# Attention probabilities turned in 32 x 32 squares by VectorE in 56 of 64 blocks of a recurrence and transformer kernel

## The chip, the cores and the metric

One core of a Trainium2 chip runs the whole program. The metric is the device time of one execution in microseconds; less is better. The profiler records one execution; its span runs from the first to the last instruction of the core.

## The reference

`x` is 64 sequences x 64 steps x 512 features, `cond` is 64 x 512, everything in 32-bit floats. Cut to what is computed:

```python
y = x + gru(cond, x)                      # hidden state starts as cond, 64 steps, D = 512
ada = cond @ ada_w + ada_b                # shift1, scale1, gate1, shift2, scale2, gate2
x1 = ln(y) * (1 + scale1) + shift1
q, k, v = split(x1 @ qkv_w + qkv_b)       # 16 heads of 128
p = softmax(q @ k.T / sqrt(128))          # 64 x 64 for each sequence and head
z = y + gate1 * ((p @ v) @ out_w + out_b)
x2 = ln(z) * (1 + scale2) + shift2
z = z + gate2 * (gelu(x2 @ ffn_w1 + ffn_b1) @ ffn_w2 + ffn_b2)
out = y + z
```

The change touches only how the probabilities `p` come to stand transposed (keys in the partitions) for the product with the values.

## The kernel before, in words

The program has two parts. `recurrence` (0 to about 716 us) runs the GRU. `transformer` (line 670) does the rest in four groups of 16 sequences (1024 tokens, eight tiles of 128). Each group is an attention stage of about 375 us and a feed-forward stage of about 207 us.

Large products are made from a high and a low half of each operand: `product` (line 1341) issues 12 matmuls of 128x512 into one PSUM bank, and this is a unit. Units are P (a head's queries or keys, evicted by ScalarE, line 1176), V (values, added to their bias by VectorE, line 1252), O (output projection, added into `y` by VectorE, line 1297), Fp and Fo (feed-forward). All units share three banks `ps_u`: a unit waits until the unit three before it has been evicted (`wait_bank`, line 953).

Attention goes through eight half visits of a group (`HALVES`), each a quarter of the heads for half of the tiles, and each half visit has two blocks (mm = 0 and 1), so there are 16 blocks in a group and 64 in all. A block is two tiles (four sequences) and four heads. Its steps, written out by the generator `attention` (line 738), are

- `pv` of the block before (line 1420), 64 small matmuls into `ps_pv`;
- `score` of this block (line 1396), 32 small matmuls into `ps_s`; VectorE takes the row maxima and subtracts them into `soft` (lines 1257, 1260);
- `lower`: ScalarE and VectorE take the halves of the attention output of the block before (lines 1214, 1278);
- `soft`: ScalarE's exponential (line 1197), VectorE's sum, reciprocal and product (lines 1266 to 1270), in place in `soft`;
- four P units for the next half visit, two V units of this block and two O units of the block before, with side work between them: `split` steps (a chunk of weights loaded by SP is cut in two halves, by ScalarE at line 1164 and VectorE at line 1243), and in the half visit i = 6 the second layer norm of four tiles (`ln_slots`, line 712: gate, norm, scale, lturn with shift, halve);
- `turn`: after the third P unit TensorE makes four transposes of 128x128 from `soft` into `ps_pt` (line 1418), and ScalarE copies them into `pT` (line 1202). `pT` is read by `pv` at the start of the next block. In the last half visit (i = 7), which has no P units ahead, the turn comes after the two V units.

The order of `steps` is one list; every engine walks it and takes what is its own, in order, so the list sets each engine's queue. `mix` (line 723) puts one slot of each side list after each unit. SP walks the same list and loads the chunk of weights three splits ahead once VectorE has finished with the buffer (`load_chunk`, line 1030). Semaphore counts stand by a step's number among those of its kind (`place`).

Of the kernel before, what the change touches and what calls it, by code (L numbers as in the profile page):

```python
# [669 lines left out]
def transformer(nc, qkv_w, qkv_b, out_w, out_b, ffn_w1, ffn_w2, ffn_b2, res_dram, gate_dram, adaT,  # L670
# [52 lines left out]
    def mix(units, *sides):  # L723

        sides = [list(s) for s in sides]
        for n, u in enumerate(units):
            yield u
            for s in sides:
                if s:
                    yield from s.pop(0)  # L730
        for s in sides:
            for slot in s:
                yield from slot

    def split(g, name, *parts):
        return [[("split", g, name, p)] for p in parts]

    def attention(g):
        prev = None
        for i, (v, hf) in enumerate(HALVES):  # L740
            new = i == 0 or HALVES[i - 1][0] != v
            for mm in range(2):
                m = 2 * hf + mm
# [21 lines left out]
                if i == 6 and mm == 1:  # L765
                    late = [[]] * 3 + split(g, ("V", 4), 0, 1)
                if i == 7:
                    late = [[]] + split(g, ("F1", 0), mm)
                ln = ln_slots(g, 2, [2 * mm, 2 * mm + 1]) if i == 6 else []
                if ahead:  # L770
                    yield from mix(ahead[:3], ln[:3], side)
                    yield ("turn", g, v, m)
                    yield from mix(ahead[3:] + values + outs, ln[3:], late)
                else:
                    for slot in side:
                        yield from slot
                    yield from values
                    yield ("turn", g, v, m)
                    yield from mix(outs, late)
# [93 lines left out]
    split_steps = [st for st in steps if st[0] == "split"]  # L873

    def ln_n(st):
        return place[("norm", *st[1:])]
# [19 lines left out]
    with ctx:  # L896
# [6 lines left out]
        def sem(name):  # L903
            return ctx.enter_context(nc.semaphore(name))
# [31 lines left out]
        s_max, s_less, s_exp, s_sum, s_rec, s_prob = (sem(f"s_{n}") for n in ("max", "less", "exp", "sum", "rec", "prob"))  # L936
        s_pT, s_at_hi, s_at_lo = sem("s_pT"), sem("s_at_hi"), sem("s_at_lo")
        s_hid_lo = sem("s_hid_lo")
# [10 lines left out]
        def wait(eng, s, value):  # L949
            if value > 0:  # L950
                eng.wait_ge(s, value)
# [203 lines left out]
        def _(act):  # L1155
            for st in steps:
# [37 lines left out]
                elif what == "soft":  # L1194
                    n = place[st]
                    act.wait_ge(s_less, n + 1)
                    nc.scalar.activation(soft[:], soft[:], ACT.Exp, scale=SCALE).then_inc(s_exp, 1)
                elif what == "turn":
                    n = place[st]
                    act.wait_ge(s_turned, n + 1)  # L1200
                    wait(act, s_head, n)
                    nc.scalar.copy(pT[:], ps_pt[:]).then_inc(s_pT, 1)
                elif what == "lower":
# [31 lines left out]
        def _(dve):  # L1235
            for st in steps:
# [16 lines left out]
                elif what == "score":  # L1253
# [4 lines left out]
                    dve.wait_ge(s_max, n + 1)  # L1258
                    wait(dve, s_turned, n)
                    nc.vector.tensor_tensor(soft[:].rearrange("p (x t) -> p x t", t=T), scores,  # L1260
                                            row_max[:].unsqueeze(2).broadcast_to([P, 8, T]), ALU.subtract).then_inc(s_less, 1)
                elif what == "soft":
# [7 lines left out]
                    nc.vector.tensor_tensor(probs, probs, row_rec[:].unsqueeze(2).broadcast_to([P, 8, T]), ALU.mult)\  # L1270
                        .then_inc(s_prob, 1)
                elif what == "lower":
                    _, _, q, m = st
# [66 lines left out]
        def _(pe):  # L1340
# [10 lines left out]
            for st in steps:  # L1351
# [44 lines left out]
                elif what == "score":  # L1396
# [15 lines left out]
                    last.then_inc(s_score, 1)  # L1412
                elif what == "turn":
                    n = place[st]
                    pe.wait_ge(s_prob, n + 1)
                    wait(pe, s_pT, n)
                    for x in range(4):
                        last = nc.tensor.transpose(ps_pt[:, x * P:(x + 1) * P], soft[:, x * P:(x + 1) * P], ident[:])  # L1418
                    last.then_inc(s_turned, 1)
                elif what == "pv":  # L1420
                    _, _, q, m = st
                    n = place[st]
                    pe.wait_ge(s_pT, n + 1)
                    pe.wait_ge(s_dve_took, taken["DVE"][place[("V", g, q, 2 * m + 1)]])
# [48 lines left out]
```

## Time and profile before

| | |
|---|---|
| median of three runs | 3020.37 us (3020.03 to 3021.91) |
| the profiled execution | 3021.72 us |
| its span | 3019.9 us |
| mean granted TensorE clock | 0.997 of full |
| instructions | 49529 |

PE is TensorE's matmul row, PEld its loading of weights, DVE VectorE, ACT ScalarE, POOL GpSimd. A matmul's end is modelled and neighbours overlap, so the times between starts say more of its pace than durations do. A unit of 12 matmuls takes about 2.72 us from start to start.

### The profile page before, as it was taken

Reading aid. Unit: us, or ns where it says so; the run is one execution under the profiler, and the core shown is the slowest. Engines: PE = TensorE matmul, PEld = TensorE weight load, DVE = VectorE, ACT = ScalarE, POOL = GpSimd, SP = SyncE. Lnnn points to the kernel's source line nnn. Section 1 sums busy time; section 2 is a strip of 40 time slices with the busy share of each in tenths; the row PEclk is TensorE's granted clock in tenths of the full one; section 3 lists DMA queues with packets and bytes.
Section 4 is the critical chain, followed back from the end, with each engine's and each line's share of the span. In section 5 each row is a group of like instructions: output and inputs, shape, how many; then the busy total and the mean of one; then the engine's idle time right before and its main releaser. Section 6 shows DMA issues by size and latency. Waiting matters only on the chain.

```text
span 3019.9 us, 49529 instructions
## 1 busy us (share of the span) xinstructions
PE 2980.0 (99%) x20625; PEld 2370.1 (78%) x20625; DVE 1356.4 (45%) x2125; ACT 1044.7 (35%) x1808; POOL 497.0 (16%) x683
## 2 busy tenths in 40 slices
PE   8999999998999999999999999999999999999999
PEld 5766767667888888878888887888888878888887
DVE  3444444443343563543446536334464363344632
ACT  4344344343222343332223433322343342233432
POOL 2232333320000220220002204000121040002202
PEclk9999999999999999999999999999999999999999
DMA  5311111122111232321212224112133141122321
GB/s 159 99 43 42 45 44 40 44 65 86 38 60 61 85 109 78 111 75 52 64 64 81 98 80 141 43 46 74 60 102 105 49 136 46 50 76 76 112 70 63
DMA packets 158722, 224.38 MB, mean 74 GB/s; under 512 B 15148, under 2 KB 89924, under 8 KB 158500
## 3 DMA queue, kind: packets, MB, share of 16 engines
q1 hardware_dynamic: 158500, 221.22, 23.5%
q8 instruction: 163, 2.67, 0.4%
q14 instruction: 59, 0.48, 0.1%
HBM read 195.67 MB, written 25.43 MB: 73 GB/s over the span
## 4 chain that ended last, share of the span: by engine, by line
PE 44%; issue 27%; POOL 4%; DMA 1%; DVE 1%; SPq 0%; ACT 0%; POOLq 0%; DVEq 0%; ACTq 0%
PE ps_u L1347 39%; PE ps_s L1409 2%; PE ps_pv L1435 2%; POOL y L1149 1%; PE ps_pt L1418 1%; POOL y L1123 1%; DMA gt<-gate_dram 1%; POOL y L1152 0%; POOL y L1126 0%; POOL xr L1143 0%; DMA res_dram<-xr 0%; POOL rstd L1137 0%; PE ps_ln L1444 0%; DVE shared_lo L1243 0%; POOL veps L1133 0%
## 5 line engine op out<-in xcount | busy, mean ns | idle before, releaser
L1347 PE MATMUL ps_u<-xnT_hi,shared_hi 128*128 128x512 f32 x2048 | 698.5, 398 | 4.0 <-PEq L73 4.0
L1347 PE MATMUL ps_u<-xnT_lo,shared_hi 128*128 128x512 f32 x1280 | 500.2, 391 | 0.0
L1347 PEld LDWEIGHTS ps_u<-xnT_hi,shared_hi 128*128 128x128 f32 x2048 | 385.8, 188 | 86.6 <-issue 4.4
L1347 PE MATMUL ps_u<-shared_lo,xnT_hi 128*128 128x512 f32 x1024 | 319.4, 393 | 1.4 <-DVE shared_lo L1243 1.4
L1347 PE MATMUL ps_u<-xnT_hi,shared_lo 128*128 128x512 f32 x768 | 284.6, 391 | 0.0
L1347 PEld LDWEIGHTS ps_u<-xnT_lo,shared_hi 128*128 128x128 f32 x1280 | 241.3, 189 | 47.2
L1123 POOL TENSOR_TENSOR y<-y,gt 128x512 f32<-128x512 f32 x32 | 45.0, 1407 | 1371.6 <-DVE y L1297 1370.7
L1214 ACT CAST at_hi<-ps_pv 128x512 fp32r<-128x512 f32 x128 | 68.7, 589 | 546.7 <-PE ps_pv L1435 546.7
L1297 DVE TENSOR_TENSOR y<-ps_u,y 128x512 f32<-128x512 f32 x192 | 131.9, 688 | 229.9 <-PE ps_u L1347 229.9
L1347 PE MATMUL ps_u<-wo_hi,at_hi 128*128 128x512 f32 x576 | 224.8, 390 | 1.8 <-issue 1.8
L1347 PE MATMUL ps_u<-wo_lo,at_hi 128*128 128x512 f32 x576 | 224.2, 389 | 0.0
L1347 PE MATMUL ps_u<-wo_hi,at_lo 128*128 128x512 f32 x576 | 224.1, 389 | 0.0
L1347 PEld LDWEIGHTS ps_u<-shared_lo,xnT_hi 128*128 128x128 f32 x1024 | 189.3, 188 | 43.8 <-issue 5.7
L1192 ACT ACTIVATE v<-ps_u,columns 128x512 f32<-128x512 f32 x128 | 88.3, 690 | 334.6 <-PE ps_u L1347 334.6
L1347 PE MATMUL ps_u<-shared_lo,xnT_lo 128*128 128x512 f32 x512 | 199.7, 390 | 0.0
L1252 DVE TENSOR_TENSOR v<-ps_u,bv 128x512 f32<-128x512 f32 x128 | 87.8, 689 | 206.0 <-PE ps_u L1347 194.6
L1347 PEld LDWEIGHTS ps_u<-xnT_hi,shared_lo 128*128 128x128 f32 x768 | 144.1, 188 | 30.4
L1176 ACT ACTIVATE kT<-ps_u,columns 128x512 f32<-128x512 f32 x128 | 88.2, 689 | 208.5 <-PE ps_u L1347 208.5
L1243 DVE TENSOR_TENSOR shared_hi<-raw,shared_hi 128x1024 fp32r<-128x1024 f32 x62 | 79.0, 1275 | 174.6 <-ACT shared_hi L1164 174.4
L1176 ACT ACTIVATE qT<-ps_u,columns 128x512 f32<-128x512 f32 x128 | 88.2, 689 | 177.9 <-PE ps_u L1347 177.9
L550 PE MATMUL ps_gate_r<-whh,hT 128*64 128x256 f32 x1024 | 125.2, 386 | 2.9 <-DMA whh<-in_L_cond_W_hh_dram 2.7
L1347 PEld LDWEIGHTS ps_u<-wo_hi,at_hi 128*128 128x128 f32 x576 | 108.1, 188 | 24.9 <-issue 2.7
(179 smaller groups left out, 5326.2 us busy)
## 6 DMA issues: line engine op xcount, KB each, us to landing
raw<-in_L_cond_qkv_w_dram SPq DMA_DIRECT2D x120, 512.0 KB, 3.8
raw<-in_L_cond_ffn_w_dram SPq DMA_DIRECT2D x64, 512.0 KB, 3.6
raw<-in_L_cond_out_w_dram SPq DMA_DIRECT2D x40, 512.0 KB, 3.4
xr<-res_dram SPq DMA_DIRECT2D x56, 256.0 KB, 2.8
x_pair<-in_x_dram SPq DMA_DIRECT2D x64, 128.0 KB, 2.7
x_res<-in_x_dram SPq DMA_DIRECT2D x128, 64.0 KB, 2.2
res_dram<-xh SPq DMA_DIRECT2D x128, 64.0 KB, 2.1
gt<-gate_dram SPq DMA_DIRECT2D x64, 128.0 KB, 3.1
```

Source lines behind the costliest of these rows:

```text
L550: last = nc.tensor.matmul(ps_gate[g][fold(c)[0], 0:HD], hT[:, k, :], whh[:, k, first:first + HD], start=(k == 0), stop=(k == KC - 1))
L1123: nc.gpsimd.tensor_tensor(y[:, t, :], y[:, t, :], gt[n2 % 2][:], ALU.mult).then_inc(s_gated, 1)
L1149: nc.gpsimd.tensor_tensor(y[:, t, :], y[:, t, :], kT[1][:, t % FIN, :], ALU.mult).then_inc(s_end_gated, 1)
L1176: nc.scalar.activation((qT, kT)[w][i % 2][:, hd, :], bank(st)[:], ACT.Identity, bias=qkvb[:, w * H + q * HQ + hd:w * H + q * HQ + hd + 1]) ...
L1192: nc.scalar.activation(v_sb[n % 2][:], bank(st)[:], ACT.Gelu, bias=bias)
L1214: nc.scalar.copy(to[:, :, s, :], ps_pv[s][:].rearrange("p (x t) -> p x t", t=T)).then_inc(s_at_hi, 1)
L1243: nc.vector.tensor_tensor(dst[1], raw[n % RAW][:].rearrange("p (k n) -> p k n", k=k), dst[0].bitcast(F32), ALU.subtract).then_inc(s_w_lo, 1)
L1252: nc.vector.tensor_tensor(v_sb[t % 2][:], bank(st)[:], bv, ALU.add).then_inc(s_dve_took, 1)
L1297: done_y = nc.vector.tensor_tensor(y[:, t, :], bank(st)[:], bias if first else y[:, t, :], ALU.add)
L1347: last = nc.tensor.matmul(bank(st)[:], a(ha, k), w(hw, k), start=(k == 0 and i == 0), stop=(k == KC - 1 and i == 2))
L1409: last = nc.tensor.matmul(ps_s[e * T:(e + 1) * T, col:col + T], q_half[:, 2 * c + e, tok:tok + T], k_half[:, 2 * c + e, tok:tok + T], star ...
L1435: last = nc.tensor.matmul(ps_pv[s][half * T:(half + 1) * T, to], v_sb[i][keys, d:d + T], pT[keys, x:x + T], start=True, stop=True)
```

## The change

A turn goes to VectorE in all blocks except those of the last half visit (i = 7), which are 8 of 64. VectorE moves `soft` to `pT` by 16 transposes a block: instruction (a, b) reads partitions 32a to 32a + 31, the b-th 32 columns of each of the four 128-column parts, and writes partitions 32b to 32b + 31, columns 32a on of each part; each of its four 32 x 32 squares is transposed. The four transposes of TensorE and the copy of ScalarE fall away in these blocks. `pv` waits for whoever made the turn. VectorE waits for its own last product of the softmax and for the `pv` of the block before, which read `pT`. The next block's subtraction into `soft` waits for the turn by whoever made it.

In the half visit i = 6, the turn moves behind the fourth P unit, and four slots of layer norm stand ahead of it, not three; layer norm slots and units keep their places towards each other. In its block mm = 1 the splits of (V, 4) stay behind the two O units. In its block mm = 0 the late splits (Q and K of the last visit) begin behind the first V unit, not behind the fourth P unit.

```diff
--- before.py
+++ after.py
@@ -763,14 +763,18 @@
                 if mm == 0 and i + 1 < len(HALVES) and HALVES[i + 1][0] != v:
                     late = split(g, ("Q", HALVES[i + 1][0]), 1) + split(g, ("K", HALVES[i + 1][0]), 1)
                 if i == 6 and mm == 1:
-                    late = [[]] * 3 + split(g, ("V", 4), 0, 1)
+                    late = [[]] * 2 + split(g, ("V", 4), 0, 1)
                 if i == 7:
                     late = [[]] + split(g, ("F1", 0), mm)
                 ln = ln_slots(g, 2, [2 * mm, 2 * mm + 1]) if i == 6 else []
-                if ahead:
-                    yield from mix(ahead[:3], ln[:3], side)
+                if ln:
+                    yield from mix(ahead, ln[:4], side)
                     yield ("turn", g, v, m)
-                    yield from mix(ahead[3:] + values + outs, ln[3:], late)
+                    yield from mix(values + outs, ln[4:], late)
+                elif ahead:
+                    yield from mix(ahead[:3], side)
+                    yield ("turn", g, v, m)
+                    yield from mix(ahead[3:] + values + outs, late)
                 else:
                     for slot in side:
                         yield from slot
@@ -872,6 +876,15 @@
     fp_place = {st: n for n, st in enumerate(st for st in unit_steps if st[0] == "Fp")}
     split_steps = [st for st in steps if st[0] == "split"]
 
+    turned = {"PE": [st for st in steps if st[0] == "turn" and HALVES.index((st[2], st[3] // 2)) == len(HALVES) - 1]}
+    turned["DVE"] = [st for st in steps if st[0] == "turn" and st not in turned["PE"]]
+
+    def turner(n):
+
+        st = next(st for st in steps if st[0] == "turn" and place[st] == n)
+        who = "PE" if st in turned["PE"] else "DVE"
+        return who, turned[who].index(st) + 1
+
     def ln_n(st):
         return place[("norm", *st[1:])]
 
@@ -934,7 +947,8 @@
         s_w_hi, s_w_lo = sem("s_w_hi"), sem("s_w_lo")
         s_score, s_turned, s_head = sem("s_score"), sem("s_turned"), sem("s_head")
         s_max, s_less, s_exp, s_sum, s_rec, s_prob = (sem(f"s_{n}") for n in ("max", "less", "exp", "sum", "rec", "prob"))
-        s_pT, s_at_hi, s_at_lo = sem("s_pT"), sem("s_at_hi"), sem("s_at_lo")
+        s_pT = {"PE": sem("s_pT_copied"), "DVE": sem("s_pT")}
+        s_at_hi, s_at_lo = sem("s_at_hi"), sem("s_at_lo")
         s_hid_lo = sem("s_hid_lo")
         s_xr, s_gt = [sem(f"s_xr{i}") for i in range(2)], [sem(f"s_gt{i}") for i in range(2)]
         s_moments, s_mv, s_veps, s_less_mean, s_rstd, s_shift_by, s_xn = (
@@ -1195,11 +1209,11 @@
                     n = place[st]
                     act.wait_ge(s_less, n + 1)
                     nc.scalar.activation(soft[:], soft[:], ACT.Exp, scale=SCALE).then_inc(s_exp, 1)
-                elif what == "turn":
+                elif what == "turn" and turner(place[st])[0] == "PE":
                     n = place[st]
-                    act.wait_ge(s_turned, n + 1)
+                    act.wait_ge(s_turned, turner(n)[1])
                     wait(act, s_head, n)
-                    nc.scalar.copy(pT[:], ps_pt[:]).then_inc(s_pT, 1)
+                    nc.scalar.copy(pT[:], ps_pt[:]).then_inc(s_pT["PE"], 1)
                 elif what == "lower":
                     _, _, q, m = st
                     n = place[st]
@@ -1256,7 +1270,9 @@
                     scores = ps_s[:].rearrange("p (x t) -> p x t", t=T)
                     nc.vector.tensor_reduce(row_max[:], scores, AX.X, ALU.max).then_inc(s_max, 1)
                     dve.wait_ge(s_max, n + 1)
-                    wait(dve, s_turned, n)
+                    if n:
+                        who, count = turner(n - 1)
+                        dve.wait_ge(s_turned if who == "PE" else s_pT["DVE"], count)
                     nc.vector.tensor_tensor(soft[:].rearrange("p (x t) -> p x t", t=T), scores,
                                             row_max[:].unsqueeze(2).broadcast_to([P, 8, T]), ALU.subtract).then_inc(s_less, 1)
                 elif what == "soft":
@@ -1269,6 +1285,17 @@
                     dve.wait_ge(s_rec, n + 1)
                     nc.vector.tensor_tensor(probs, probs, row_rec[:].unsqueeze(2).broadcast_to([P, 8, T]), ALU.mult)\
                         .then_inc(s_prob, 1)
+                elif what == "turn" and turner(place[st])[0] == "DVE":
+
+
+                    n = place[st]
+                    dve.wait_ge(s_prob, n + 1)
+                    wait(dve, s_head, n)
+                    to, frm = (a[:].rearrange("p (x b t) -> p x b t", x=4, b=4) for a in (pT, soft))
+                    for a in range(4):
+                        for b in range(4):
+                            last = nc.vector.transpose(to[b * 32:(b + 1) * 32, :, a, :], frm[a * 32:(a + 1) * 32, :, b, :])
+                    last.then_inc(s_pT["DVE"], 1)
                 elif what == "lower":
                     _, _, q, m = st
                     n = place[st]
@@ -1410,17 +1437,18 @@
                                                             q_half[:, 2 * c + e, tok:tok + T],
                                                             k_half[:, 2 * c + e, tok:tok + T], start=True, stop=True)
                     last.then_inc(s_score, 1)
-                elif what == "turn":
+                elif what == "turn" and turner(place[st])[0] == "PE":
                     n = place[st]
                     pe.wait_ge(s_prob, n + 1)
-                    wait(pe, s_pT, n)
+                    wait(pe, s_pT["PE"], turner(n)[1] - 1)
                     for x in range(4):
                         last = nc.tensor.transpose(ps_pt[:, x * P:(x + 1) * P], soft[:, x * P:(x + 1) * P], ident[:])
                     last.then_inc(s_turned, 1)
                 elif what == "pv":
                     _, _, q, m = st
                     n = place[st]
-                    pe.wait_ge(s_pT, n + 1)
+                    who, count = turner(n)
+                    pe.wait_ge(s_pT[who], count)
                     pe.wait_ge(s_dve_took, taken["DVE"][place[("V", g, q, 2 * m + 1)]])
                     wait(pe, s_at_lo, 2 * n)
                     for i in range(2):
```

## Rows read from the trace of the kernel before

**Rows 1.** The page, part 1: busy us, share of the span, instructions.

```profile
PE 2980.0 (99%) x20625; PEld 2370.1 (78%) x20625; DVE 1356.4 (45%) x2125; ACT 1044.7 (35%) x1808; POOL 497.0 (16%) x683
```

**Rows 2.** Windows: stretch, length, busy PE, PEld, DVE, ACT, POOL, clock, DMA, GB/s.

```profile
716.00:1091.00 375.00, 373.66 (x3049) 307.54 (x3048) 163.14 (x232) 117.15 (x169) 26.13 (x35) 1.00 0.20 63
...
2462.00:2837.00 375.00, 373.71 (x3048) 307.53 (x3047) 163.90 (x234) 116.24 (x168) 30.61 (x40) 1.00 0.21 67
```

**Rows 3.** The list of waits: us in total, times, longest.

```profile
ACT v L1192 <- PE ps_u L1347: 334.6, 120, 11.5
DVE y L1297 <- PE ps_u L1347: 327.1, 205, 2.5
...
PEld ps_pv L1435 <- issue: 26.1, 64, 1.3
```

**Rows 4.** Timeline of TensorE around one turn: start, us, line, operation, count.

```profile
866.26 0.39 PE L1347 MATMUL ps_u<-xnT_hi,shared_lo 128*128 128x512 f32 x1
...
868.30 0.39 PE L1347 MATMUL ps_u<-xnT_hi,shared_lo 128*128 128x512 f32 x1
868.53 0.60 PE L1418 MATMUL ps_pt<-ident,soft 128*128 128x128 f32 x4
868.88 0.48 PE L1347 MATMUL ps_u<-xnT_hi,shared_hi 128*128 128x512 f32 x1
...
871.50 0.39 PE L1347 MATMUL ps_u<-xnT_hi,shared_lo 128*128 128x512 f32 x1
```

**Rows 5.** ScalarE's copy of the turned probabilities: ns min/median/max.

```profile
L1202 ACT COPY pT<-ps_pt x64: 572/578/589, 728.4 to 2824.8; 128x512 f32<-128x512 f32 x64
```

**Rows 6.** VectorE's groups of three sizes (busy, mean ns), then a timeline row.

```profile
L1297 DVE TENSOR_TENSOR y<-ps_u,y 128x512 f32<-128x512 f32 x192 | 131.9, 688 | 229.9 <-PE ps_u L1347 229.9
...
L470 DVE TENSOR_TENSOR ar<-ps_gate_r,gi_r 128x256 f32<-128x256 f32 x64 | 27.2, 425 | 101.4 <-PE ps_gate_r L550 101.4
...
L403 DVE COPY hT<-ps_gate_z 128x128 f32<-128x128 f32 x64 | 18.7, 292 | 80.3 <-PE ps_gate_z L530 80.3
...
861.66 1.28 DVE L1278 TENSOR_TENSOR at_lo<-ps_pv,at_hi 128x512 fp32r<-128x512 f32 x2
```

**Rows 7.** Timeline of VectorE: an ordinary block, then one with weight halves.

```profile
863.80 0.69 DVE L1270 TENSOR_TENSOR soft<-soft,row_rec 128x512 f32<-128x512 f32 x1
873.59 1.23 DVE L1243 TENSOR_TENSOR shared_hi<-raw,shared_hi 128x1024 fp32r<-128x1024 f32 x1 [9.09 <-ACT shared_hi L1164]
...
919.72 1.23 DVE L1243 TENSOR_TENSOR shared_lo<-raw,shared_lo 128x1024 fp32r<-128x1024 f32 x1 [1.50 <-ACT shared_lo L1164]
...
924.10 0.69 DVE L1252 TENSOR_TENSOR v<-ps_u,bv 128x512 f32<-128x512 f32 x1
...
929.54 0.69 DVE L1297 TENSOR_TENSOR y<-ps_u,y 128x512 f32<-128x512 f32 x1 [2.03 <-PE ps_u L1347]
```

**Rows 8.** Timelines of VectorE, TensorE and GpSimd in the two layer norm blocks.

```profile
1021.33 1.34 DVE L1331 TENSOR_TENSOR tmp<-tmp,adaT 128x512 f32<-128x512 f32 x1
...
1046.97 1.31 DVE L1331 TENSOR_TENSOR tmp<-tmp,adaT 128x512 f32<-128x512 f32 x1
...
1050.41 0.69 DVE L1329 TENSOR_TENSOR tmp<-ps_ln,adaT 128x512 f32<-128x512 f32 x1
1051.13 0.69 DVE L1331 TENSOR_TENSOR tmp<-tmp,adaT 128x512 f32<-128x512 f32 x1
...
1058.26 1.22 DVE L1243 TENSOR_TENSOR shared_lo<-raw,shared_lo 128x1024 fp32r<-128x1024 f32 x1
...
1029.10 0.39 PE L1347 MATMUL ps_u<-wo_hi,at_hi 128*128 128x512 f32 x1
...
1059.72 0.50 PE L1347 MATMUL ps_u<-shared_lo,xnT_hi 128*128 128x512 f32 x1
...
1046.45 1.28 POOL L1143 TENSOR_TENSOR xr<-y,xr 128x512 f32<-128x512 f32 x1
```

## The prediction

> **What bounds the kernel now.** I read the page's busy shares first, then the table of stages, then the list of waits, then TensorE's timeline around one turn. TensorE is busy for 99% of the span, VectorE for 45%, ScalarE for 35% and GpSimd for 16% [rows 1]. A mean could hide a stage with another bound, so the stages count: the first attention stage (716 to 1091 us, 16 of the 64 blocks) has TensorE busy for 373.66 of 375.00 us at a granted clock of 1.00, VectorE for 163.14 us, and the last of the four, like the two between, looks the same within 1 us [rows 2]. The waits point the same way: VectorE's adds and ScalarE's copies wait for TensorE's products hundreds of microseconds in all, while the longest wait in front of one of TensorE's attention steps is 26.1 us over 64 times, in its own issue and not for an engine [rows 3]. So in attention nearly every microsecond taken out of TensorE's row is a microsecond off the end, until something that TensorE needs comes late. This is a question of what VectorE's new work delays.
>
> **What is removed.** A turn on TensorE is four 128x128 transposes. Their modelled durations, 270 ns each, overlap, so I don't multiply them; I take the surplus in start times. Ten products in a row start from 866.26 to 868.30 us, 9 steps of 0.227 us. From the last product ahead of the turn (868.30) to the 12th behind it (871.50) are 3.20 us, where 12 ordinary steps would take 12 x 0.227 = 2.72 [rows 4]. The turn costs 3.20 - 2.72 = 0.48 us: 0.35 for the four, the rest in the restart of the products behind them. All 56 turns that move sit between two such products, 14 in each of four groups, and have the same surplus; the 8 that stay (the last half visit of each group) keep theirs. Gain on TensorE: 56 x 0.48 = 26.9 us.
>
> ScalarE loses 56 copies of 0.58 us [rows 5]. I cost that at nothing: ScalarE waits for TensorE in attention [rows 3], and its work isn't late anywhere that I rely on. The semaphore waits that change on TensorE (its product with the values waits for VectorE's turn and not for ScalarE's copy) are one for one. The turn is wanted only at the start of the next block, some 12 us or more after VectorE can have finished it in an ordinary block, because the block order puts five products of 2.72 us (12 x 0.227) between.
>
> **What is added.** VectorE gets 16 square transposes of 32 partitions x 128 elements per block, 896 in all. No such instruction is in the trace. The nearest row by size is the copy of 128x128 elements, 292 ns. The step between the sizes agrees: 688 ns at 512 elements, 425 at 256, so 1.03 ns per element, which gives 293 ns at 128 [rows 6]. That is one alone. Two independent ones overlap: the pair of 682 ns subtractions takes 1.28 us and not 1.36, so each next one costs 0.60, some 0.08 less than its duration [rows 6]. The 16 squares are independent, and all but the last signal nothing. So one costs between 0.21 (0.29 - 0.08) and 0.29 us, a turn between 3.4 and 4.7 us. I call a turn's length T and take T = 3.4, since independent neighbours overlap wherever the trace shows them. As an outer bound stands the full 688 ns of an instruction four times as long: T = 11.0. Below 3.4 nothing is gained, since VectorE isn't waited for.
>
> The Trainium skill, "VectorE: DVE Perf Modes", section "The three transpose paths", has 311 ns for one VectorE transpose of 128x128 bf16; by estimate T = 16 x 0.311 = 5.0, a little above my upper bound for T, and the sum would come to 3000. Its section "Rules for kernel authors" speaks against the change: a 128x128 transpose belongs on TensorE where the result may go to PSUM. No run here shows yet which is right for 16 small squares in a row.
>
> **Where the new work could be late.** VectorE works in order, so I looked for what is queued behind a turn: the adds that free PSUM banks (three banks: a product waits for the add of the product three before) and the halves of the weights. In an ordinary block (868 us) VectorE is done with the softmax at 864.49 and idle for 9.09 us before the next instruction [rows 7]; 3.4 or 4.7 us fit in. Where weight halves stand ahead of the turn (917 to 930 us) VectorE is free at 920.95. Behind the turn stand one half (1.22) and the first values' add (0.69), which the second output product needs; that product starts 0.2 us ahead of the add at 929.54, less the 0.48 gained: 928.86. So T may be 928.86 - 920.95 - 1.91 = 6.0 us [rows 7].
>
> The tightest are the two blocks of each group with layer norms in them, 8 in all. The change puts the turn there behind the first tile's shift, which ends at 1022.67 in the one and 1048.28 in the other. In the first, the values' add behind the turn must end before the product that starts at 1029.10 - 0.48: T up to 1028.62 - 0.69 - 1022.67 = 5.2 us. In the second stand behind the turn, until the last half of the next values' weights: six adds and subtractions at 0.60, a shift pair of 1.41 and two halves of 1.22, 7.45 us in all. With T = 3.4 that last half ends at 1048.28 + 3.4 + 7.45 = 1059.13. TensorE wants it at 1059.72 - 0.48 = 1059.24, and the handing over takes up to 0.24 us (the half ended at 1059.48 before, with the product at 1059.72 unaffected) [rows 8]. So this is late by 0.1 us, four times: 0.4 us lost. At T = 4.7 it is late by 1.4, 5.6 us lost. Moving the layer norm's slots by one product changes none of TensorE's steps, and SP's loads of weights follow VectorE's halves, which move by at most T in a queue that is three deep: nothing, as the halves ahead of a turn don't move at all.
>
> GpSimd and VectorE do disturb each other: the second half of the shift takes 1.34 and 1.31 us instead of 0.69 while GpSimd adds [rows 8]. That addition ends before the turn begins (1046.45 + 1.28 = 1047.73 against 1048.28), so I charge nothing; if the turns slowed by as much as that shift did, they'd be in the second rival.
>
> **Sum.** 26.9 - 0.4 = 26.5 us. The profiled execution took 3021.7 us, 1.8 around its span of 3019.9; it stands 1.35 us above the median of the runs, 3020.4. Expected: 3021.7 - 26.5 = 2995.2 for an execution like it, 2993.9 as the median.
>
> **Rivals.**
> First, TensorE's gap fills up again (its order has some hidden partner, or the products behind restart late all the same): 3020. Against it, VectorE and ScalarE both wait about 2 us for each product in attention. Chance 0.05.
>
> Second, dear squares, T from 5.2 to 7.1 (0.33 to 0.44 us each). Then both layer norm blocks stall, the first by T - 5.2 and the second by T - 3.3, four times each. At T = 6.0 this is 4 x (0.8 + 2.7) = 14.0 us lost: 3020.4 - 26.9 + 14.0 = 3007.5. For it: a turning instruction must collect a square before it writes the first row, which no row here prices. Against it: only the elements and the restart are seen to cost anything on VectorE [rows 6]. Chance 0.13.
>
> Third, slower than before: VectorE becomes the bound of the layer norm blocks and of the blocks with weight halves ahead of the turn. This decides from where the losses reach 26.9: 4 x ((T - 5.2) + (T - 3.3) + (T - 6.0)) = 26.9 at T = 7.1, 0.44 us a square. With the outer bound, T = 11.0, the three give 4 x (5.8 + 7.7 + 5.0) = 74 us, so 3020.4 - 26.9 + 74 = 3067 or more, since the two other kinds of block with halves ahead (T up to about 7.2) join in. Against it: a square would have to cost 1.5 times the 292 ns of a copy of as many elements. Chance 0.07.
>
> **How the numbers follow.** The forecast with T up to 5.2 has 0.75; it spans 2993.5 (nothing lost) to 4 x 1.9 = 7.6 us lost, 3001. For the range I take 2992.3, 1.2 us below for the error of reading the surplus to 0.01 us (56 x 0.01 = 0.6) and the spread of medians, up to 3001.5. Left out are most of the rivals, nearly 2 in 10 when some misjudged part of the forecast is allowed for. A measurement of this kernel can tell about 0.2%, 6 us, from no change, so the border is 3014.3. Faster: 0.75 + 0.12 (the second rival but its last piece) = 0.87. Same: 0.05 + 0.01 = 0.06. Slower: 0.07.
>
> **What would show it.** Right: in the changed trace VectorE has 896 squares of 0.2 to 0.3 us, VectorE's busy time is up by 190 to 260 us, TensorE's transposes of probabilities are 32 in place of 256, and products of neighbouring projections run through in steps of 0.227 us where 868.53 stood. The stage 716 to 1091 is shorter by 14 x 0.48 = 6.7 us. The first product of the last visit's values may show a short wait for VectorE's half. Wrong: squares of over 0.33 us, a wait of TensorE for the values' add in the layer norm blocks, or a step to the first product of a projection that stays above 0.227 where no transpose stands any more.

## The result, and the profile after

The changed kernel takes 3005.84 us (median of five runs, 3005.20 to 3006.25) against 3020.37 before: ratio 0.995, with a 95% interval of 0.9939 to 0.9961. It is faster by 14.5 us, where 26.5 were forecast, and lies above the range of 2992.3 to 3001.5 us. The profiled execution took 3005.20 us, its span is 3003.4.

The page of the changed kernel, part 1, against [rows 1]:

```profile
PE 2951.4 (98%) x20401; PEld 2346.0 (78%) x20401; DVE 1621.5 (54%) x3021; ACT 1018.5 (34%) x1752; POOL 498.1 (17%) x683
```

TensorE has 28.6 us less busy time, ScalarE 26, VectorE 265 us more. But the span went down by 16.5 us only, and TensorE's share fell to 98%: part of the time in which it no longer works, it waits. The first attention stage shows the same against [rows 2] (length, busy PE, PEld, DVE, ACT, POOL, clock, DMA share, GB/s):

```profile
716.00:1091.00 375.00, 371.12 (x3011) 305.15 (x3010) 232.22 (x462) 113.29 (x159) 30.65 (x42) 1.00 0.20 64
```

TensorE is busy for 2.5 us less in the same 375 us, and VectorE's 163 us are 232. The list of waits names two places (before, the first of them had 1.4 us in 3 times and the second 2.5 in 3):

```profile
PE ps_u L1374 <- DVE shared_lo L1257: 8.4, 19, 0.7
...
PE ps_pv L1463 <- issue: 5.8, 7, 0.8
```

The square itself, from the list of the tile of the turned probabilities (count, ns min/median/max), and one turn in an ordinary block of VectorE's timeline, against [rows 7]:

```profile
L1297 DVE STREAM_TRANSPOSE pT<-soft x896: 291/303/309, 722.6 to 2780.2; 32x128 f32<-32x128 f32 x180
```

```profile
860.71 0.69 DVE L1286 TENSOR_TENSOR soft<-soft,row_rec 128x512 f32<-128x512 f32 x1
861.44 5.04 DVE L1297 STREAM_TRANSPOSE pT<-soft 32x128 f32<-32x128 f32 x16
870.01 1.23 DVE L1257 TENSOR_TENSOR shared_hi<-raw,shared_hi 128x1024 fp32r<-128x1024 f32 x1 [3.53 <-ACT shared_hi L1178]
```

An instruction takes 303 ns, near the copy of 292 ns of [rows 6], but 16 of them take 5.04 us: 0.316 from start to start. They don't overlap at all. Up to the next instruction T is 5.07.

The surest reading is by blocks, from one score product's first matmul to the next one's, which repeats to 0.05 us from group to group in both traces:

| block of a group | turn | before | after | difference |
|---|---|---|---|---|
| 1 to 3, 5 to 7, 9, 11 (read at block 6) | moved | 24.67 | 24.18 | -0.49 |
| 4, 8, 10 (values' weight halves ahead of the turn) | moved | 24.79 | 24.79 | 0.00 |
| 12 (first layer norm block) | moved | 25.64 | 26.05 | +0.41 |
| 13 (second layer norm block) | moved | 25.64 | 25.13 | -0.51 |
| 14 (first of the last half visit) | kept | 13.79 | 14.49 | +0.70 |

Blocks are counted from 0. Block 0 is a shorter block (17.4 us) and becomes shorter by the same 0.49. So the gain is there 14 times a group, 6.9 us, and three places give back 3 x 0.49 = 1.5, 0.90 and 0.70 us: 3.1 a group, 12.3 in all. Summed directly, from the first score to block 15's in each of the four groups, attention became 15.0 us shorter; the medians differ by 14.5. The rest moves by itself: between the traces of these kernels the first score comes up to 2 us, and the score after a feed-forward stage up to 1 us, sooner or later.

The first place, blocks 4, 8 and 10. VectorE's second half of the values' weights, the turn behind it, then TensorE's last product of the projections and the first of the values:

```profile
818.32 1.23 DVE L1257 TENSOR_TENSOR shared_lo<-raw,shared_lo 128x1024 fp32r<-128x1024 f32 x1 [1.49 <-ACT shared_lo L1178]
819.46 5.04 DVE L1297 STREAM_TRANSPOSE pT<-soft 32x128 f32<-32x128 f32 x16
...
818.95 0.39 PE L1374 MATMUL ps_u<-xnT_hi,shared_lo 128*128 128x512 f32 x1
819.69 0.70 PE L1374 MATMUL ps_u<-shared_lo,xnT_hi 128*128 128x512 f32 x2 [0.35 <-DVE shared_lo L1257]
```

The product of 819.69 comes 0.74 us after the one ahead and not 0.23; it waits for the half that ends at 819.55, ahead of the turn. The second place, block 12: VectorE's shift, the turn, the two adds of values (and others between), then TensorE's last output product and the product with the values:

```profile
1015.84 1.84 DVE L1358 TENSOR_TENSOR tmp<-tmp,adaT 128x512 f32<-128x512 f32 x1
1017.60 5.04 DVE L1297 STREAM_TRANSPOSE pT<-soft 32x128 f32<-32x128 f32 x16
1022.67 0.69 DVE L1266 TENSOR_TENSOR v<-ps_u,bv 128x512 f32<-128x512 f32 x1
...
1026.54 0.68 DVE L1266 TENSOR_TENSOR v<-ps_u,bv 128x512 f32<-128x512 f32 x1
...
1026.11 0.39 PE L1374 MATMUL ps_u<-wo_hi,at_lo 128*128 128x512 f32 x1
1027.32 1.16 PE L1463 MATMUL ps_pv<-pT,v 64*64 64x64 f32 x64 [0.83 <-issue]
```

The product with the values comes 1.21 us after the last output product. In the kernel before it came after 0.32 at the same place:

```profile
1031.59 0.39 PE L1347 MATMUL ps_u<-wo_hi,at_lo 128*128 128x512 f32 x1
1031.91 1.16 PE L1435 MATMUL ps_pv<-pT,v 64*64 64x64 f32 x64
```

It reads both value tiles of its block, and the second add ends at 1027.22. The list calls this wait "issue"; that it is for the add is read from these times and from the kernel, which waits for the second values' add there, and the experiments bear it out. The third place, block 14: the second layer norm block's turn, VectorE's last half of the last visit's values, then TensorE's score and first product of those values:

```profile
1041.87 0.69 DVE L1358 TENSOR_TENSOR tmp<-tmp,adaT 128x512 f32<-128x512 f32 x1
1042.48 5.04 DVE L1297 STREAM_TRANSPOSE pT<-soft 32x128 f32<-32x128 f32 x16
...
1053.99 1.22 DVE L1257 TENSOR_TENSOR shared_lo<-raw,shared_lo 128x1024 fp32r<-128x1024 f32 x1
...
1053.53 1.15 PE L1436 MATMUL ps_s<-kT,qT 128*64 128x64 f32 x32
1055.35 0.70 PE L1374 MATMUL ps_u<-shared_lo,xnT_hi 128*128 128x512 f32 x2 [0.67 <-DVE shared_lo L1257]
```

The product waits until 1055.35 for the half that ends at 1055.21.

### The profile page after: what moved, and what is told of

It reads as the page before. It is cut to its first block, busy times and chain, and to the rows that moved or that the text cites. A ratio compares the mean times of both kernels' runs of the same rounds, so it can differ in the third digit from the quotient of the medians.

```text
span 3003.4 us, 49865 instructions
## 1 busy us (share of the span) xinstructions
PE 2951.4 (98%) x20401; PEld 2346.0 (78%) x20401; DVE 1621.5 (54%) x3021; ACT 1018.5 (34%) x1752; POOL 498.1 (17%) x683
## 4 chain that ended last, share of the span: by engine, by line
PE 68%; issue 4%; DVE 3%; ACT 1%; POOL 1%; DMA 0%; POOLq 0%; SPq 0%; DVEq 0%; ACTq 0%
PE ps_u L1374 63%; PE ps_pv L1463 2%; PE ps_s L1436 2%; DVE shared_lo L1257 1%; PE ps_ln L1472 1%; DVE pT L1297 1%; ACT shared_lo L1178 0%; DVE xnT_lo L1363 0%; DVE tmp L1356 0%; POOL y L1163 0%; DVE tmp L1358 0%; POOL y L1166 0%; DVE y L1324 0%; ACT xnT_hi L1246 0%; DMA kT<-gate_dram 0%
## 5 line engine op out<-in xcount | busy, mean ns | idle before, releaser
L1297 DVE STREAM_TRANSPOSE pT<-soft 32x128 f32<-32x128 f32 x896 | 270.8, 302 | 12.1
```

Of the source, the lines that this page charges most:

```text
L1297: last = nc.vector.transpose(to[b * 32:(b + 1) * 32, :, a, :], frm[a * 32:(a + 1) * 32, :, b, :])
```

## The experiments

**The weights' halves one product earlier.**

```diff
-                    side = [[]] + split(g, ("V", v), 0, 1)
+                    side = split(g, ("V", v), 0, 1)
```

> Theory 1 (the transposes on TensorE covered the weights' way): in the 12 blocks with values' weights ahead of the turn, the first values' product waits for VectorE's half of the weights, whose start is set by the second and third projection, not by the turn; TensorE gets there 0.49 us earlier and waits 0.6. With the halves one product earlier each such block takes 24.18 us in place of 24.79: 12 x 0.61 = 7.3 us less than the changed kernel, 2998.5 us. Rival (the turn on VectorE, 5.06 us long, is what delays these blocks): the blocks stay at 24.79 us and the time at 3005.8 us.

Measured: 2999.24 us, ratio to before 0.9929 (0.9912 to 0.9945). Blocks 4, 8 and 10 take 24.18 us, 0.61 less each, and no other block changes. VectorE's timeline in block 4:

```profile
813.55 1.22 DVE L1257 TENSOR_TENSOR shared_lo<-raw,shared_lo 128x1024 fp32r<-128x1024 f32 x1 [0.45 <-ACT shared_lo L1178]
816.27 1.23 DVE L1257 TENSOR_TENSOR shared_lo<-raw,shared_lo 128x1024 fp32r<-128x1024 f32 x1 [1.50 <-ACT shared_lo L1178]
817.41 5.04 DVE L1297 STREAM_TRANSPOSE pT<-soft 32x128 f32<-32x128 f32 x16
822.77 0.69 DVE L1266 TENSOR_TENSOR v<-ps_u,bv 128x512 f32<-128x512 f32 x1 [0.32 <-PE ps_u L1374]
```

The second half now ends at 817.50 and the turn follows; the values' add at 822.77 waits for TensorE and not the other way round. The turn on VectorE, as long as before, had no part in this loss.

The same edit in the kernel before:

> The same halves one product earlier in the kernel before. Theory 1: there the turn on TensorE covered all but 0.11 us of the wait, so 12 x 0.11 = 1.3 us less than before, 3019.1 us. If the halves were late by the same 0.6 us before and after, which theory 1 denies: 3013 us. If the edit costs something of its own (loads, ScalarE's order): over 3020.4 us.

Measured: 3019.80 us, ratio 0.9996 (0.9986 to 1.0005), which by itself is no difference; but its blocks 4, 8 and 10 take 24.67 us in place of 24.79 and all others are the same to 0.01, so the 12 x 0.11 = 1.3 us are in the trace. Before, TensorE's transposes and their restart filled 0.49 of the 0.6 us by which the half was late. In these blocks removing them brought nothing: the wait grew by as much as they had taken.

**The turn in a gap of VectorE in the layer norm blocks.** It moves from behind the fourth P unit to behind the second, with two slots of layer norm ahead of it and not four; units and layer norm slots keep their places towards each other.

```diff
-                    yield from mix(ahead, ln[:4], side)
+                    yield from mix(ahead[:2], ln[:2], side)
                     yield ("turn", g, v, m)
-                    yield from mix(values + outs, ln[4:], late)
+                    yield from mix(ahead[2:] + values + outs, ln[2:], [[]] * 2 + late)
```

> Theory 2 (VectorE's queue is too full behind the turn in the layer norm blocks): with the turn in the 5.1 us in which VectorE waits for GpSimd between the two tiles' statistics, the wait of the values' product (0.90 us, first layer norm block) and the one of the last visit's values (0.70 us) both go: 4 x 1.60 = 6.4 us less than the changed kernel, 2999.4 us. Rival (VectorE and GpSimd get in each other's way): the 16 squares take more than 5.06 us beside GpSimd's two additions, or those additions more than 1.3 us each, the second tile's statistics come late and the layer norm transpose on TensorE waits: 3003 to 3010 us.

Measured: 3000.36 us, ratio 0.9935 (0.9920 to 0.9949). Blocks 12 and 13 take 25.15 us (-0.49 each), block 14 is back at 13.79. VectorE between the statistics of the two tiles, and GpSimd's additions beside the squares:

```profile
1008.16 0.18 DVE L1346 BATCH_NORM_AGGREGATE mv<-stat 128x2 f32<-128x6 f32 x1
1008.27 5.05 DVE L1297 STREAM_TRANSPOSE pT<-soft 32x128 f32<-32x128 f32 x16
1013.43 0.69 DVE L1342 BATCH_NORM_STATS2 stat<-y 128x6 f32<-128x512 f32 x1
...
1010.73 1.30 POOL L1137 TENSOR_TENSOR y<-y,gt 128x512 f32<-128x512 f32 x1
1012.10 1.29 POOL L1140 TENSOR_TENSOR y<-y,xr 128x512 f32<-128x512 f32 x1
```

VectorE had waited here for 5.1 us. The 16 squares take 5.05 us beside GpSimd and GpSimd's additions 1.3 us as ever, so the rival falls: these squares and GpSimd's additions don't get in each other's way.

**Both.**

> Both edits touch different blocks, so by theories 1 and 2 they add: 3005.8 - 7.3 - 6.4 = 2992.1 us, 14 blocks a group all shorter than before by 0.49 us and the 12 by 0.6. If a third cost that both theories miss is in the changed kernel, more than 2994 us.

Measured: 2992.42 us, ratio 0.9907 (0.9892 to 0.9922), 28 us faster than before. All 56 blocks with a moved turn are 0.49 or 0.61 us shorter, block 14 is unchanged, and the first attention stage has TensorE as busy as in [rows 2]:

```profile
716.00:1091.00 375.00, 373.67 (x3028) 308.32 (x3027) 235.76 (x463) 116.18 (x163) 30.82 (x42) 1.00 0.21 66
```

No third cost shows.

**A short turn.**

```diff
                     for a in range(4):
-                        for b in range(4):
-                            last = nc.vector.transpose(to[b * 32:(b + 1) * 32, :, a, :], frm[a * 32:(a + 1) * 32, :, b, :])
+                        last = nc.vector.transpose(to[:, :, a, :], frm[:, :, a, :])
```

> The turn here is 4 transposes of 128 partitions x 128 elements instead of 16 of 32 partitions: each square is turned within its own 32 partitions and none moves to another, so the product with the values gets other numbers. If an instruction costs its 0.316 us whatever its partitions: a turn of 1.27 us. If the squares themselves are what costs (16 x 4 squares of 32 x 32): 5.06 us again and 3005.8 us. With the short turn theory 2 takes the two waits of the layer norm stage away (4 x 1.60 us) and theory 1 leaves the values' weights as late as they are: 2999.4 us, the 12 blocks still 24.79 us. If the length of the turn were to blame in those 12 too: 2992 us.

Measured: 2999.90 us, ratio 0.9931 (0.9915 to 0.9948).

```profile
862.02 0.89 DVE L1296 STREAM_TRANSPOSE pT<-soft 128x128 f32<-128x128 f32 x4
```

The four take 0.89 us, 0.19 from start to start after the first: transposes can overlap. Blocks 12 and 14 lose nothing (25.15 and 13.79), and blocks 4, 8 and 10 stay at 24.8 with a turn of 0.9 us. This parts the two causes: 6.4 us depend on the turn's length, 5.9 don't.

**A long turn.** (Not shown: the line that makes the tile `spare`.)

```diff
+                    extra = spare[:].rearrange("p (x b t) -> p x b t", x=4, b=4)
+                    for a in range(2):
+                        for b in range(4):
+                            nc.vector.transpose(extra[b * 32:(b + 1) * 32, :, a, :], frm[a * 32:(a + 1) * 32, :, b, :])
```

> Eight more squares per turn, written to a spare tile: a turn of 24 x 0.316 = 7.6 us. Theory 2, by VectorE's queue: the first layer norm block loses the 2.5 us that the turn is longer, the second together with the last visit's values another 2.5, the block with the next visit's halves behind the turn about 1: 4 x 6.1 = 24 us more than the changed kernel, 3030 us, so the change would be slower than before at this length, as the third rival had it from 7.1 us on. All other blocks 24.18 us as at 5.06. Rival (VectorE has room, its share is only 54%): 3006 to 3010 us.

Measured: 3033.11 us, ratio 1.0043 (1.0028 to 1.0058): slower than before. Block 12 of the first group, with the turn in two lines of VectorE's timeline and the two adds of values:

```profile
1020.42 2.51 DVE L1299 STREAM_TRANSPOSE spare<-soft 32x128 f32<-32x128 f32 x8
1022.94 5.05 DVE L1302 STREAM_TRANSPOSE pT<-soft 32x128 f32<-32x128 f32 x16
1028.02 0.69 DVE L1267 TENSOR_TENSOR v<-ps_u,bv 128x512 f32<-128x512 f32 x1
...
1031.89 0.68 DVE L1267 TENSOR_TENSOR v<-ps_u,bv 128x512 f32<-128x512 f32 x1
```

Against the changed kernel block 12 loses 2.5 us more (3.1 in the first group), 13 and 14 together 2.5 (5.2 in the first), block 8, the only one with weight halves both ahead of its turn and behind it, 1.1. All others are the same to 0.1, but for block 0 of the last group (0.16). So outside the layer norm blocks and block 8 VectorE has room for a turn of 7.6 us.

**What a small instruction costs.** Four more forms of the 16 steps; three of them were run once, so their readings are from the trace and not from the time. Copies in place of transposes (the operands, which stay, are left out):

```diff
-                            last = nc.vector.transpose(...)
+                            last = nc.vector.tensor_copy(...)
```

> The 16 transposes are replaced by 16 copies of the same 32 x 128 elements from and to the same places, so nothing is turned and the product gets other numbers. If small neighbours overlap as the pair of subtractions did and only transposes don't: 0.21 us each, 3.4 us in all or less, no wait left in the layer norm stage and 2999.4 us. If every small instruction pays its full length: 0.3 us each, 5 us in all, 3005 us.

Measured, one run: 3001.88 us.

```profile
862.24 3.70 DVE L1297 COPY pT<-soft 32x128 f32<-32x128 f32 x16
```

Neither expectation holds: a copy is shorter than was taken, 218 ns, and from start to start it takes 0.23, so copies don't overlap either. With T = 3.7 block 12 loses nothing and block 14 loses 0.45. Next the loops swapped:

```diff
-                    for a in range(4):
-                        for b in range(4):
+                    for b in range(4):
+                        for a in range(4):
```

> The loops over a and b are swapped, so that four squares in a row write the same 32 partitions and read different ones; before they read the same and wrote different ones. The result is the same. In the changed kernel the squares don't overlap (0.316 us from start to start, 0.303 long), while 4 transposes of 128 partitions do (0.89 us in all). Theory 3a (a change of the partitions written makes the next one wait): 3 of 4 squares then overlap, 12 x 0.21 + 4 x 0.32 = 3.8 us a turn, and with it 1.3 us of the 1.6 us of waits per group are gone: 3000.5 us. Theory 3b (any instruction that moves data to other partitions, or has 32 of them, waits for the one before): 5.06 us and 3005.8 us.

Measured: 3005.96 us, ratio 0.9954 (0.9937 to 0.9970), every step 0.31 to 0.32 us: 3a falls. Then squares that stay in their partitions, `to[a * 32:(a + 1) * 32, :, b, :]`:

> 16 squares of 32 x 128 that stay in their own partitions, so the probabilities come out in the wrong places. Theory 3b in its first form (the move between partitions costs): about 0.21 us each, 3.4 us a turn, 2999.4 us. In its second form (32 partitions at a time are what doesn't overlap): 0.316 us each, 3005.8 us.

Measured, one run: 3000.64 us.

```profile
861.29 3.58 DVE L1297 STREAM_TRANSPOSE pT<-soft 32x128 f32<-32x128 f32 x16
```

Starts are 0.23 to 0.24, 0.19, 0.19 and 0.27 us apart, and so on. The 0.27 stand where the next group of 32 partitions begins: the square ahead takes 0.257 and the next one starts 0.013 after its end, as all of them do in the changed kernel; within a group it starts some 0.065 before the end. So neither being 32 partitions high nor being a transpose stops them. Last, four in a row from one group of partitions to the next, `to[(a + 1) % 4 * 32:((a + 1) % 4 + 1) * 32, :, b, :]`:

> 16 squares of 32 x 128, four in a row from the same 32 partitions to the same other 32 (the next group of 32), so the probabilities come out in the wrong places. With squares in their own partitions three of four steps were 0.19 us; with the change's order, and with the loops swapped, all were 0.31 to 0.32. If the move to other partitions is what doesn't overlap: 0.316 us each and 5.06 us a turn, 3005.8 us. If it is that neighbours differ in the partitions that they read or write: 0.19 in a row again, 3.6 us a turn, 3000.6 us.

Measured, one run: 3002.07 us.

```profile
862.30 3.58 DVE L1297 STREAM_TRANSPOSE pT<-soft 32x128 f32<-32x128 f32 x16
```

3.58 us again, with the same steps: a square that moves to other partitions overlaps too, if the one ahead reads and writes the same partitions as it does. With the change's order neighbours read the same and write different ones, with the loops swapped the reverse, and neither overlapped. The change's 16 squares are 16 different pairs of read and written partitions, so no order of them has two such neighbours. Why only such neighbours overlap wasn't tried further. All VectorE instructions in the trace of the kernel before are 128 partitions high, so its overlapping pairs couldn't show this.

**More turns on VectorE.** The best version with the first turn of the last half visit too (60 of 64), behind its first values' add (not shown: the lines that put that turn between the two V units):

```diff
-    turned = {"PE": [st for st in steps if st[0] == "turn" and HALVES.index((st[2], st[3] // 2)) == len(HALVES) - 1]}
+    turned = {"PE": [st for st in steps if st[0] == "turn" and (st[2], st[3]) == BLOCKS[-1]]}
```

> The best so far (2992.4 us) and the turn of the first block of the last half visit on VectorE too, behind its first values' add: 60 of 64. By VectorE's queue (softmax ends, add, 5.06 us of squares, second add) the second add ends about when the product with the values can start, so 4 x 0.49 = 2.0 us less: 2990.5 us. If that add comes later than I count: up to 2.5 us lost per group, 3000 us.

Measured: 2991.58 us, ratio 0.9904 (0.9890 to 0.9919), not to be told from 2992.42. Counted from its score, block 14 takes 13.79, 13.85, 13.39 and 13.62 in the four groups, where 13.30 was forecast. All 64, with both turns of the last half visit between the two V units:

> The best version with the turns of both blocks of the last half visit on VectorE, all 64. By VectorE's queue: 0.49 us gained in each of 8 blocks, 3.9 us; in the very last block of a group the output weights' halves, the softmax, an add, 5.06 us of squares and the second add stand in a row behind a late score, and the output product waits about 1.3 and the product with the values 0.8 us: 8 us lost. 2992.4 + 4.5 = 2997 us. If VectorE has more room there than I count: 2989 us.

Measured: 3005.62 us, ratio 0.9948 (0.9931 to 0.9965). In the first group the output product starts 1.32 us after the product ahead of it (0.23 without a wait) and the product with the values 0.94 (0.32 without): 1.1 and 0.6 us lost, a little less than counted. What I had missed is behind them: the layer norm of the feed-forward stage comes late as well, and TensorE stands still.

```profile
1085.31 0.39 PE L1375 MATMUL ps_u<-xnT_hi,shared_hi 128*128 128x512 f32 x1
1088.01 0.66 PE L1473 MATMUL ps_ln<-ident,xn 128*128 128x128 f32 x4 [2.30 <-ACT xn L1236]
1088.42 0.66 PE L1375 MATMUL ps_u<-xnT_hi,shared_hi 128*128 128x512 f32 x1
1088.87 0.63 PE L1375 MATMUL ps_u<-xnT_lo,shared_hi 128*128 128x512 f32 x1
1089.30 0.63 PE L1375 MATMUL ps_u<-xnT_hi,shared_hi 128*128 128x512 f32 x1
```

Its windows there (length, busy PE, PEld, DVE, ACT, POOL, granted clock, DMA share, GB/s):

```profile
1084.00:1085.40 1.40, 1.40 (x8) 1.08 (x6) 1.08 (x1) 0.29 (x1) 1.32 (x2) 1.00 0.50 177
1085.40:1088.40 3.00, 0.70 (x6) 0.40 (x5) 1.53 (x3) 1.26 (x2) 2.92 (x7) 1.00 0.00 0
1088.40:1092.00 3.60, 3.60 (x12) 2.83 (x11) 2.79 (x4) 2.46 (x4) 2.64 (x5) 0.53 0.36 105
1092.00:1096.00 4.00, 4.00 (x21) 3.31 (x20) 2.48 (x4) 2.72 (x4) 0.00 (x0) 1.00 0.53 168
```

After 2.7 us without a start the products come 0.43 us apart and not 0.23, and the granted clock of the stretch from 1088.4 to 1092 us is 0.53: TensorE was at the lower of its two levels, 1.2 GHz, for nearly all of it, and back at 2.4 from 1092 on. The same stretch of 2.69 us without a start stands in all four groups, but the clock did not fall behind each. In the second and third group the products run on at full pace; in the fourth it fell too, 1.5 us after TensorE had started again (0.5 us after in the first). Here are the second group's window and the fourth's:

```profile
1668.00:1674.00 6.00, 6.00 (x30) 4.93 (x29) 5.38 (x7) 4.81 (x8) 2.00 (x3) 1.00 0.59 175
2822.90:2825.40 2.50, 2.50 (x7) 1.96 (x6) 2.43 (x3) 1.76 (x2) 1.26 (x2) 0.50 0.39 88
```

Against the kernel with both edits, the way from block 15's score to the next group's first is 4.9 us longer in the first group and 3.1 and 2.8 in the next two, where the clock stayed up.

## Why the prediction was wrong

TensorE as the bound, and the size of the gain, held: 0.49 us for a turn against 0.48 read from [rows 4], in each of the 14 blocks of a group, once the kernel's other waits are out of the way. Without the three losses the kernel takes 2992.4 us. The edit for the first of them also removed 1.3 us of wait that the kernel before had; without that bonus it would be 2993.7, where the prediction had 2993.9. So the whole error lies in what the sum charged for waits: 0.4 us, where three places cost 12.3.

Three steps failed. The first is "a turn between 3.4 and 4.7 us ... I take T = 3.4". Small neighbours were taken to overlap as the pair of subtractions in [rows 6] does. They do so only where both read and write the same partitions; these squares take 0.316 us each, T = 5.07, above my upper bound. For the bound I counted an instruction's duration and not the 13 ns between two. The Trainium skill's 311 ns ("VectorE: DVE Perf Modes", "The three transpose paths"), for another type and size, agrees with the 303 ns measured, and the T of 5.0 estimated from it was the better value.

The second set T's limit in the first layer norm block: "T up to ... 5.2 us" looked at the wrong reader. It asked when the first values' add must free its bank, and overlooked that the next block's product with the values reads both value tiles, so that the second add, five instructions later, must be done. At T = 5.07 this was 0.90 us late, which puts the limit at 4.2 us; at 3.7 and 3.6 nothing was late. It cost 4 x 0.90 = 3.6 us. The bank's own limit of 5.2 was not reached.

The term for the last visit's values was right in kind: late by 0.70 us at T = 5.07 where "T - 3.3" gives 1.8. The whole queue began 1.1 us earlier, for two reasons. TensorE's layer norm transposes, and the shift behind them, came 0.5 us sooner in the block, as in every kernel without TensorE's turns. And the shift took 0.69 us at 1041.87 against 1.31 in [rows 8], because GpSimd's addition began only behind it, at 1042.57; the long turn in block 12 had held up the adds that GpSimd waits for. (This is read from the traces; no run tests it by itself.) With a turn of 3.6 us (squares in their own partitions) GpSimd was not held up, and the shift was slowed even more than before:

```profile
1040.82 1.80 DVE L1358 TENSOR_TENSOR tmp<-tmp,adaT 128x512 f32<-128x512 f32 x1
...
1040.79 1.29 POOL L1157 TENSOR_TENSOR xr<-y,xr 128x512 f32<-128x512 f32 x1
```

There the two changes cancel and the formula fits: the loss was 0.33 and 0.47 us at 3.58 us (squares in their own partitions, squares shifted) and 0.45 at 3.70, where it gives 0.3 and 0.4. That it holds there is in part luck. It cost 4 x 0.70 = 2.8 us.

The third step has the largest part, 5.9 us. It was "all 56 turns ... have the same surplus. Gain on TensorE: 56 x 0.48". For blocks 4, 8 and 10 the surplus is there, but it covered another wait: the half of the values' weights is set off by the third projection, takes ScalarE's copy and VectorE's subtraction, and was already 0.11 us late behind the fourth projection and the turn. With the turn gone there is only the fourth projection. The half's row stands in [rows 7], at 919.72, and ends at 920.95; I asked what comes behind it and not when TensorE reads what it writes. This step and not T weighs most: with turns of 3.58 us, near my T, the kernel still took 3000.6 and 3002.1 us, one run each, some 7 to 8 above the forecast.

The third rival priced what a longer turn does: from 7.1 us on slower than before, and at 7.6 us the kernel is slower, by 12.7 us. Its price, 4 x (2.4 + 4.3 + 1.6) = 33 against 26.9, gives 3026.7 where 3033.1 was measured. It lacks the 5.9 us that no turn's length changes. That its other terms add up is partly luck: from the second group on they measured 3.4, 3.2 and 1.1 us, the first too low and the others too high, and the first group lost 3.4 us more. The second rival didn't come about, as T stayed just below 5.2, though what it feared, a layer norm block that stalls, began from 4.2 us. The first rival was right for 12 of the 56 blocks: their gap filled up again. GpSimd's effect on the squares, charged at nothing, was nothing.

## What to carry to other kernels

Work taken off the bounding engine is a gain only where nothing else comes due behind it: for each place it is removed from, find the next thing that this engine reads from another and when that is ready, with the removed time gone. For work added to an engine that works in order, follow everything behind it to its last reader, not only to the nearest one. Then put it where the engine waits anyway: the same 16 squares cost 6.4 us in one place and nothing in another.

## What was not expected of the hardware

- VectorE's square transposes of 32 partitions x 128 elements overlapped their neighbours (0.19 us from start to start) only where both read the same partitions and wrote the same ones. Where either differed, the next one started 0.013 us after the end: 0.27 us from start to start behind one that itself followed a like one (0.257 us long), 0.31 to 0.32 behind one that didn't (0.30 us long).
- A single stretch of 2.69 us without a start (2.3 us idle) was followed by TensorE's lower clock in two of four groups (0.53 granted from 1088.4 to 1092 and 0.50 from 2822.9 to 2825.4), and not in the other two. Where it fell, the wait cost more than its own length.
- Single-source squares on VectorE and additions of two inputs on GpSimd ran side by side without loss (5.05 and 1.3 us), while VectorE's shift with two inputs took up to 1.84 us instead of 0.69 beside a like addition.
